# Rotary attention: GpSimd adds all four key tiles of probabilities, and the product with ones is made once for a head

## The edit

After GpSimd has added tiles 2 and 3 of both heads, it waits for its own four adds and adds the second half of `PS` to the first, 1024 elements on each partition in one instruction. TensorE waits for that, and multiplies the first half alone with ones, one product for each head in place of two.

```diff
             "wa_in wo_in b_in cs_in wa_hi wo_hi w_lo mvs rsd xn xlo xb stq stk tt tev "
-            "ones rot a mx mcol sT ex add pv us sumt cfd chi clo y res met dve pool").split()}
+            "ones rot a mx mcol sT ex add added pv us sumt cfd chi clo y res met dve pool").split()}
...
                     nc.gpsimd.tensor_tensor(PS[:, i, f, :], PT[:, f, 2 * i, :], PT[:, f, 2 * i + 1, :], ALU.add
                                             ).then_inc(s["add"], 1)
+                if i:
+                    pool.wait_ge(s["add"], 4 * (g + 1))
+                    nc.gpsimd.tensor_tensor(PS[:, 0, :, :], PS[:, 0, :, :], PS[:, 1, :, :], ALU.add).then_inc(s["added"], 1)
...
             def key_sums(g):
                 wait(pe, s["cfd"], g)
-                for i in range(2):
-                    pe.wait_ge(s["add"], 4 * g + 2 * i + 2)
-                    for f in range(2):
-                        ins = nc.tensor.matmul(V_ps[f * DV:(f + 1) * DV, (g + 1) % 2, 0:L], ones[:, :], PS[:, i, f, :],
-                                               start=(i == 0), stop=(i == 1))
+                pe.wait_ge(s["added"], g + 1)
+                for f in range(2):
+                    ins = nc.tensor.matmul(V_ps[f * DV:(f + 1) * DV, (g + 1) % 2, 0:L], ones[:, :], PS[:, 0, f, :],
+                                           start=True, stop=True)
                 ins.then_inc(s["us"], 1)
```

## What the kernel has to compute

```python
qkv = x @ W_attn                                  # 16 query heads of 16, 4 key heads of 16, 4 value heads of 64
q = _apply_rope(q.astype(jnp.float32), sin, cos).astype(x.dtype)
k = _apply_rope(k.astype(jnp.float32), sin, cos).astype(x.dtype)
...
scores = jnp.einsum('bkgqd,bkld->bkgql', qg, k) / D_K ** 0.5
probs = jax.nn.softmax(scores, axis=-1)           # over 512 keys
ctx = jnp.einsum('bkgql,bkle->bkgqe', probs, v)
...
return ctx @ W_out + b_out
```

## The kernel as it stood

| | |
|---|---|
| time, median of 3 | 1590.35 us (1586.98 to 1591.53) |
| time of the profiled execution, and its span | 1589.71 us, 1588.0 us |
| busy over the span | TensorE 1364.4, VectorE 938.3, ScalarE 688.2, GpSimd 679.4 us |
| from 260 to 716 us (rotary attention), of 456 us | TensorE 404.87, VectorE 280.57, ScalarE 205.88, GpSimd 264.45 us busy |
| product with ones (L1099) | 256 matmul records, the first at 261.3 us, the last at 716.2 us |
| adds of key tiles (L818) | 128 of 128x512, 160.7 us busy, 1277 ns each |

### Profiler output for the unedited kernel

One profiled execution on the slowest core, in us unless ns is written; L12 is line 12 of the kernel. 1 busy time (PEld: TensorE's weight loads), 2 busy tenths in 40 slices (PEclk: granted clock), 3 DMA queues, 4 the chain that ended last, 5 costly groups with the idle time before them and its releaser, 6 DMA issues. The chain is left out here.

```text
span 1588.0 us, 23534 instructions
## 1 busy us (share of the span) xinstructions
PE 1364.4 (86%) x8284; PEld 1048.6 (66%) x8284; DVE 938.3 (59%) x1817; ACT 688.2 (43%) x1547; POOL 679.4 (43%) x583
## 2 busy tenths in 40 slices
PE   5799747998998998888569947978999999999898
PEld 5799732443443443347569946757899989999777
DVE  6445477666656656655495666745655555555465
ACT  2344323544443444441325413436555555555453
POOL 5555353764763764443635616444211111111153
PEclk9999956999998999996689977989999999999999
DMA  7444120000000000003435212012000000000101
GB/s 268 147 151 146 48 70 0 1 1 1 1 0 1 1 1 1 1 1 126 151 103 176 98 34 100 1 53 67 14 1 1 1 0 0 0 1 1 64 14 41
DMA packets 51266, 74.98 MB, mean 47 GB/s; under 512 B 4033, under 2 KB 42081, under 8 KB 51169
## 3 DMA queue, kind: packets, MB, share of 16 engines
q1 hardware_dynamic: 48096, 65.30, 12.5%
q0 software_dynamic: 3072, 8.39, 1.6%
HBM read 57.17 MB, written 16.52 MB: 46 GB/s over the span
## 5 line engine op out<-in xcount | busy, mean ns | idle before, releaser
L919 DVE TENSOR_REDUCE gqa_M<-gqa_A_ps 128x2 f32<-128x1024 f32 x126 | 153.9, 1221 | 165.9 <-PE gqa_A_ps L1069 165.5
L818 POOL TENSOR_TENSOR gqa_PS<-gqa_PT 128x512 f32<-128x512 f32 x128 | 160.7, 1277 | 187.5 <-ACT gqa_PT L877 184.5
L877 ACT ACTIVATE gqa_PT<-gqa_S_ps 128x512 f32<-128x512 f32 x256 | 141.3, 597 | 157.4 <-PE gqa_S_ps L1079 155.9
L1314 POOL TENSOR_TENSOR win_E<-win_E,win_inverse 128x512 f32<-128x512 f32 x64 | 66.7, 1042 | 294.7 <-DVE win_inverse L1437 294.7
L1090 PE MATMUL gqa_V_ps<-gqa_PT,gqa_V 128*64 128x512 f32 x512 | 132.9, 642 | 14.5 <-ACT gqa_PT L877 14.0
L1352 ACT ACTIVATE win_E<-win_S_ps,win_negmax 128x128 f32<-128x128 f32 x256 | 90.6, 366 | 118.8 <-DVE win_negmax L1433 118.8
L277 POOL TENSOR_TENSOR moe_wi_l<-moe_wi_raw,moe_wi_h 128x2048 fp32r<-128x2048 f32 x16 | 73.8, 4612 | 135.1 <-ACT moe_wi_h L308 135.0
L322 ACT ACTIVATE moe_hg<-moe_bank 128x320 f32<-128x320 f32 x128 | 56.1, 438 | 165.5 <-PE moe_bank L516 99.6
L527 PE MATMUL moe_bank<-moe_wo_h,moe_h_h 128*128 128x256 f32 x384 | 110.1, 287 | 0.0
L527 PE MATMUL moe_bank<-moe_wo_h,moe_h_l 128*128 128x256 f32 x384 | 108.6, 283 | 0.0
L527 PE MATMUL moe_bank<-moe_wo_l,moe_h_h 128*128 128x256 f32 x384 | 108.6, 283 | 0.0
(11 more groups left out here) (290 smaller groups left out, 3975.6 us busy)
## 6 DMA issues: line engine op xcount, KB each, us to landing
moe_wi_raw<-in_L_ffn_wi SPq DMA_DIRECT2D x16, 1024.0 KB, 5.0
moe_wo_raw<-in_L_ffn_wo SPq DMA_DIRECT2D x16, 1024.0 KB, 8.0
moe_xg<-slots SPq DMA_DIRECT2D x16, 256.0 KB, 7.6
expert_rows<-moe_ys SPq DMA_DIRECT2D x16, 256.0 KB, 2.2
slots<-moe_h_l SPq DMA_DIRECT2D x5, 512.0 KB, 9.6
all_X<-in_L_attn_x SPq DMA_DIRECT2D x4, 512.0 KB, 6.4
win_raw<-in_L_attn_Wo SPq DMA_DIRECT2D x8, 256.0 KB, 3.1
win_raw<-in_L_attn_Wq SPq DMA_DIRECT2D x6, 256.0 KB, 2.7
```

Source lines behind the costliest of these rows:

```text
L818: nc.gpsimd.tensor_tensor(PS[:, i, f, :], PT[:, f, 2 * i, :], PT[:, f, 2 * i + 1, :], ALU.add).then_inc(s["add"], 1)
L877: nc.scalar.activation(PT[:, f, k, :], S_ps[:, n % SRING, :], ACT.Exp, scale=SCALE).then_inc(s["ex"], 1)
L919: nc.vector.tensor_reduce(M[:, j, p, :], first_scores(g, j)[:, 0:2, 0:L], AX.X, ALU.max).then_inc(s["mx"], 1)
L1314: nc.gpsimd.tensor_tensor(E[:, t % 2, :, :], E[:, t % 2, :, :], inverse[:, t % 2, :].unsqueeze(2).to_broadcast([P, BLK * PAIRS, KEYS]), AL ...
```

## A guess before measuring

TensorE was taken to bound the changed stage; savings less stalls gave some 1 us in each of three rotating batches and 2 to 3 us in the last, 5 to 6 us less in all: 1585 us, range 1577 to 1598 us.

## On the chip

The edit cost 2.4% of the run time.

The changed kernel takes 1626.83 us (median of 4, 1622.46 to 1631.99) against 1590.8 us before (median of 4, the three executions given above and one more): a ratio of 1.0245, 95% interval 1.0221 to 1.0269. It is 36 us slower, outside the range of the prediction and on the other side of it.

The account below looks back on a forecast made before the run.

Parts of the forecast that it names:

- The size of the added instruction: On GpSimd, one add over 128x1024 per step, put at 2.5 us, as two of 128x512 take 2.50 us together.
- The stalls ahead of the product: TensorE waiting for GpSimd's added instruction before the product with ones: about 0.5, 1.2 or some 2.4 us, depending on the step.
- the first product behind a rotation: First step with rotation work, GpSimd already late: 1.20 us idle becomes about 1.3 us delay, the stall some 2.4 us.
- The work saved: On TensorE, half of the product with ones removed in each of 32 steps: 0.97 us a step, about 31 us in all.
- The steps in which "the extra add is hidden": Steps where GpSimd's adds end at 589.42 and the product starts at 593.85: no stall, 0.97 us gained.
- The clock: TensorE's clock in the stage: no loss in the sum, only a possible extra low-clock stretch per batch, some 4 us each.
- the strongest way to the other side: New stalls bring one more low-clock stretch per batch, each some 4 us, giving 1601 us; chance of slower 0.24.

## Review

### Why the prediction was wrong

The main cause of the slowdown is GpSimd's time. In the steps in which GpSimd also rotates keys and queries for the next batch, one more instruction of 2352 ns brings its work to 14.2 us, where TensorE's step was 13.1 us in the first of them, and TensorE then waits for it. With that instruction alone, its result read by nobody and TensorE's work as before, the kernel took 1614.88 us against 1585.95, 28.9 us more; the first three of the four batches, in which GpSimd rotates for the next one, became 32.4 us longer together, nearly the 33.3 us of the whole change, and the last one did not. With the change left out in the 12 steps just ahead of or within the rotation, the first three batches took 346.6 us, as before, in the trace of the fastest of four executions; with the whole change they took 380.0. The second cause is TensorE's clock in the last batch, 14.5 us.

On TensorE's side the loss of the whole change can be estimated from its busy times. From 260 us to the end of the stage it was idle for 51.1 us of 456 before, and for 80.0 us of 501 after. It was busy for 404.9 us before and for 421.0 us after; in a kernel that makes half the product and adds nothing on GpSimd, so the same work as after, it was busy for 375.6 us, at a granted clock of 0.97 against 0.86. So some 29 us of work were saved, 29 us of idle time came in, and 45 us are matmuls made longer by the low clock. The prediction's sum had the first two nearly right, and the third at nothing.

- **The size of the added instruction** was put at 2.5 us and measured 2.35 us. Right.
- **The stalls ahead of the product** were put at 0.5, 1.2 and 2.4 us, some 25 us in all. The trace shows 0.43 to 0.45 and 1.05 to 1.26 us at these places, and 26.2 us in all. Right in kind and in sum. The 2.4 us, forecast for the first product behind a rotation, were 1.25 or 1.26 us there in all three batches; a stall of 2.46 us came once, at another product of the first batch, and that it agrees is luck.
- **The work saved** was put at 0.97 us a step, about 31 us. Four records take 1.08 us where eight took 1.94, so it is 0.86 us a step: a full-clock step without rotation went from 12.3 to 11.4 us. With half the product and no other change the kernel became 18.0 us faster by the medians (1567.94 us), and in the traces the stage 24 us shorter; about 3 us went into waits for GpSimd's queries. Right in kind, too large.
- **The steps in which "the extra add is hidden"**, as GpSimd's old adds ended long before the product, were forecast to gain 0.97 us each. This is the step that failed first. It took GpSimd's lateness to matter only ahead of the product with ones. The transposes of the next batch's queries also read what GpSimd makes; before, GpSimd finished them at 581.66 us and TensorE was ready at 581.72 us, 0.06 us to spare. With the added instruction read by nobody, these transposes waited 3.69, 2.38 and 2.38 us, once in each of the first three batches. With the whole change, TensorE had mostly waited already, ahead of the products, 17.7 us in these batches; the transposes waited 1.99 us in the third batch alone, and in the first two TensorE came to them late, at the low clock. In all three the step with these transposes lost: 22.2, 20.8 and 21.2 us in place of 17.5. GpSimd's work in a step with rotation was not added up and compared with TensorE's step.
- **The clock** was put at nothing in the sum, and that is the term that turned its sign: the 45 us estimated above, where the sum came to a gain of 5 to 6 us. It stood beside the sum as the strongest way to the other side, one more low stretch a batch, 4 us each, 1601 us. The cause was right and its size too small: in the last batch, where GpSimd has time enough, the granted clock was 0.84 in place of 0.98 and the batch 14.5 us longer. With TensorE's stalls filled with unused products the clock there was 1.00, and the batch took 107.7 us against 107.0 before. The Trainium skill, page "TensorE: Matmul & The Clock Gate", Part 1, says that "the default state is throttled, and activity releases the throttle"; the trace agrees in that eight records took 1.94 us at full clock and 3.68 us behind a wait.
- **VectorE's wait for GpSimd** was not in the sum. Its normalisation of the next batch took 4.50 us in place of 2.40, as GpSimd's add ran in its midst, and 2.39 us in a kernel with no add in that step; TensorE's wait behind it grew by the same 2.1 us. The Trainium skill, page "SBUF — State Buffer", section "Who interferes with whom", says that a `tensor_scalar` of VectorE, in a mode that uses two ports, can contend with GpSimd for a shared pair of ports, and that the one which comes second blocks. The trace agrees: one of the four instructions took 2501 ns and the shortest 401, beside an add of 2.34 us.

What stays open: how much of the 33 us of the first three batches is waiting in itself and how much the low clock behind the waits. Filling the stalls ahead of the product with unused products raised the granted clock there from 0.87 to 0.93 and won 1.3 us only; but these products are work of their own in the steps without a stall. Of the 10.8 us that the other 20 added instructions cost where nobody waits, the normalisation explains some 2.1 us a batch; the rest was not followed. Nor is it known why, with the change left out in those 12 steps, the median, 1605.51 us, lies 10 us above the traced execution.

### What to carry to other kernels

Work given to an engine that is "43% busy" over the whole program is not free for that: it has to be free for each of the engine's readers. So follow its queue to the next thing that it makes for another engine, and compare its busy time in the fullest step with the length of that step. A saving of 1 us on the bounding engine that puts a stall of 1 us ahead of it is no even trade when the stall lowers its clock. Where a moved instruction runs beside another engine's, look at the other's durations too.

### What the runs showed of the hardware

The clock fell where waiting and less work came together. In the last batch, in one trace of each kernel, the granted clock was 0.98 before, 1.00 with half the product and no added wait, 0.96 with the added waits and the whole product, and 0.84 with the waits and half the product; with unused products in the place of the stalls it was 1.00. With the whole change, the longest idle time of TensorE in that batch was 1.2 us. One VectorE instruction, 0.40 us at its shortest, took 2.5 us when an add of GpSimd of 2.34 us ran beside it.
